# A decoder layer on eight cores: four low weight parts and two q expansions go to other engines, under new hand orders

## The chip, the cores and the metric

One Trainium2 chip, eight cores. Each core runs the same program on its own eight batches; nothing is exchanged between cores. The metric is the device time of the slowest core, in microseconds (us). The engines of a core are TensorE (PE in the profile), ScalarE (ACT), VectorE (DVE), GpSimd (POOL) and SyncE (SP), which here only issues DMAs. Each runs its own list of instructions in order and waits on semaphores.

## What is computed

A decoder layer with three parts, each with a residual and a layer norm behind it, on x of 64 x 128 x 128 in fp32:

```python
x = layernorm(x + self_attention(x))      # 16 heads of 8; chunks of 16 rows: local, and atrous with dilation 3
x = layernorm(x + cross_attention(x, ctx))  # one head of 128 over 77 rows of context
x = layernorm(x + ffn(x))

def ffn(x):                               # 8 experts, all of them for every row; H = 128, F = 512
    router = softmax(x @ w_router); gating = softmax(x @ w_gating / 0.1)
    h = silu(einsum('bsh,ehf->ebsf', x, w_gate)) * einsum('bsh,ehf->ebsf', x, w_up)
    y = einsum('ebsf,efh->ebsh', h, w_down)
    cw = router * gating; cw /= cw.sum(-1) + 1e-9
    return einsum('ebsh,bse->bsh', y, cw)
```

## The kernel before

**Units.** The eight batches of a core are four units (0 to 3) of two batches. Each unit goes through self attention, cross attention and the router. Two sets of buffers and of PSUM banks `pair` (halves A and B) serve units 0 and 2, and units 1 and 3.

**The experts.** They run in 20 slots: unit 0 alone with experts 0 to 3, units 0 and 1 with experts 4 to 7, units 1 and 2 with 0 to 3, units 2 and 3 with 4 to 7, unit 3 with 0 to 3. The slots make 64 steps; each has a `gate` and an `up` (TensorE into one of three banks `ring`), a `silu` (ScalarE), an `h` (VectorE, silu times up), a `high` (ScalarE, h rounded to fp32r), a `low` (GpSimd, what the rounding left) and a `down` (TensorE into `y_ps`). At the end of a slot `y` (VectorE) multiplies `y_ps` by the expert's weights `cwb` and `add` (GpSimd) sums up. Each product of gate, up and down is three fp32r matmuls: high by high, high by low, low by high (lines 629 to 631).

**Weight parts.** The 24 weight blocks of 128 x 512 (8 experts x gate, up, down) need a high part `wH` (ScalarE, `piece` n) and a low part `wL`. Before, all low parts are `lo:n` on GpSimd, line 1132: `wraw` minus `wH`, 1.3 us each. The code has a second way that no order used so far: `lo:n` on TensorE, two matmuls into a bank that is still free (`ident` by `wraw` in fp32, then `nid`, the negative identity, by `wH` in fp32r), and `le:n` on ScalarE, which copies the bank to `wL`. The first gate waits for all `le`.

**Steps of a unit.** `q k vs`: projections; `qe0 qe1`: q spread to a block diagonal by head, one per batch (GpSimd, line 1145; ScalarE has a form of its own with four activations); `sc0 sc1 scl`: scores; `sm0 sm1 sml`: maximum and subtraction; `e0 e1 el`: exponentials; `rs nm0 nm1`: sums and division; `tr0 tr1`: transposes of the probabilities; `av0 av1`: probabilities by V; `oc0 oc1`: copies out; `wo`, `pow1`, `ln1`: output projection and first norm; `x1t qx kv sx ex pt ax pow2 ln2`: cross attention and second norm; `x2t th tl rt cw`: the input of the experts, its high and low parts, and the router. `cs` (SP) stores the router's weights to DRAM and `share` n loads them for slot n into `cwb`, spread over all partitions, 128 KB for each unit of the slot.

**V of units 2 and 3.** Units 0 and 1 pick the rows of V by matmuls (`v0` to `v4`). For units 2 and 3 `vh` (ScalarE) copies V out of PSUM, `vo` (SP) stores it to DRAM, and `vi` (SP) brings it back with 18 DMAs of 64 KB, each a chunk repeated four times; `vm` (ScalarE, line 772, four activations) then masks it by head, and `av0` needs all of it.

**What sets the order.** One string per engine, `ORDER`, written out ahead of time. A token with a colon is a step of a unit (`av0:2`); without one it is the next of its kind, and `down#4` below means the down of number 4, counted from 0. An engine never leaves its order: what stands behind a waiting step waits too. `fill` on TensorE is two matmuls on zeros. The lines of waits that matter here:

```python
if t > 0:
    pe.wait_ge(y_taken, t)                        # down, first step of slot t: y of the slot before
dve.wait_ge(cwb_in[pos], 16 * cwb_parts(n))       # y: the share of its slot
elif at > 0:
    pe.wait_ge(silu_ready, at)                    # up
pe.wait_ge(rest_ready, len(PE_PARTS))             # gate 0: every le
sp.wait_ge(v_stored[k], 16 * g)                   # vi: vo has landed
```

ScalarE needs its table reloaded (`ACT_TABLE_LOAD`) where it changes between exponentials (`e0 e1 el ex cw`) and `silu`; copies need none.

Of the kernel before, what the change touches and what calls it, by code (L numbers as in the profile page):

```python
# [58 lines left out]

ORDER = {  # L60
# [35 lines left out]
    ),  # L96
    "POOL": (
# [3 lines left out]
        "lo:21 low low low low nm1:3 lo:22 x1b:2 add xb:3 pow2:2 low add lo:23 low low low low pow1:3 low low x1b:3 "  # L101
        "low add low low low pow2:3 low low add low low pow3 low add low low low low add low add low low low low low "
        "low low add low add low low pow3 low low low low add low low low add low low low low add low add low low low "
        "add low low add pow3 pow3"
# [1136 lines left out]
```

## Time and profile before

| | |
|---|---|
| time, three runs | 229.01, 229.98, 230.75 us; median 229.98 |
| the profiled execution | 227.38 us; span of its slowest core 225.6 us |
| spans of the eight cores | 218.7 to 225.6 us |
| TensorE busy on the slowest core | 206.0 us, 91% |
| GpSimd, ScalarE, VectorE busy | 176.9, 148.1, 136.2 us |
| DMA | 16.58 MB |

Times in the profile are us from the start of the core's span. "Busy" of TensorE counts pipelined matmuls whose ends are modelled, so it shows where TensorE has work, not how fast it goes. A row of a timeline gives start, duration, engine, line, operation, what it writes and reads, and how often in a row; in brackets the idle time ahead of it and what ended that. The granted clock of TensorE is 1.0 at its higher level (2.4 GHz) and 0.5 at its lower (1.2 GHz).

### The profile page before, as it was taken

The numbers are of one execution on the slowest core, as the hardware profiler recorded it, in microseconds if no ns is written. First come the engines' busy times: TensorE is split into PE (matmuls) and PEld (weight loads), VectorE is DVE, ScalarE is ACT, GpSimd is POOL, SyncE is SP. The second block draws the span as 40 slices with busy tenths as digits, with TensorE's granted clock in tenths as the row PEclk, the third lists the DMA queues.
The fourth block names the chain that finished last, engine by engine and source line by source line (L and its number), as shares of the span: only waits on it lengthen the run. The fifth ranks groups of instructions, "written<-read, shape, count | busy, mean of one in ns | idle before, by whom it ended". The sixth has DMA issues, their size and how long they took to land.

```text
span 225.6 us, 4108 instructions; the slowest of 8 cores (218.7 to 225.6 us)
## 1 busy us (share of the span) xinstructions
PE 206.0 (91%) x1386; PEld 176.0 (78%) x1386; DVE 136.2 (60%) x339; ACT 148.1 (66%) x298; POOL 176.9 (78%) x163
## 2 busy tenths in 40 slices
PE   2999988799999559999999999999999999999990
PEld 2787867679899459787898887877878888899980
DVE  0489998357886463688577738464465454433622
ACT  2356576797879098687759887657956555656422
POOL 2787969979999708889989777867696697968881
PEclk9999999999999959999999999999999999999999
DMA  7999901201222202222220002200001222200001
GB/s 172 280 312 332 334 32 34 54 9 34 27 66 88 87 11 71 50 91 91 92 85 0 0 6 69 91 30 0 1 3 29 50 92 59 99 5 0 4 1 47
DMA packets 13781, 16.58 MB, mean 73 GB/s; under 512 B 2080, under 2 KB 12480, under 8 KB 13760
## 3 DMA queue, kind: packets, MB, share of 16 engines
q1 hardware_dynamic: 13088, 15.09, 22.7%
q10 hardware_dynamic: 528, 0.63, 1.0%
q0 software_dynamic: 144, 0.59, 1.0%
q8 instruction: 11, 0.18, 0.4%
q14 instruction: 10, 0.08, 0.1%
HBM read 15.36 MB, written 0.95 MB: 72 GB/s over the span
## 4 chain that ended last, share of the span: by engine, by line
PE 64%; DVE 10%; SPq 7%; ACT 7%; DMA 5%; POOL 3%; issue 2%; POOLq 0%; ACTq 0%; DVEq 0%
PE ring L629 11%; PE ring L631 11%; PE ring L630 11%; SPq L406 7%; PE y_ps L629 6%; PE y_ps L631 6%; PE y_ps L630 6%; PE pair L581 4%; DMA Vst<-vd 3%; DVE wide L982 3%; DMA xT<-xT_in 1%; DVE Vst L943 1%; PE pair L477 1%; ACT keys L810 1%; DVE smax L952 1%
## 5 line engine op out<-in xcount | busy, mean ns | idle before, releaser
L1171 POOL TENSOR_TENSOR hL<-sh,hH 128x512 fp32r<-128x512 f32 x64 | 82.2, 1299 | 24.1 <-ACT hH L862 23.7
L1052 DVE TENSOR_TENSOR sh<-sh,ring 128x512 f32<-128x512 f32 x64 | 43.8, 685 | 45.0 <-ACT sh L856 25.7
L629 PE MATMUL ring<-x2H,wH 128*128 128x512 f32 (+1 forms) x160 | 58.8, 367 | 0.1
L631 PE MATMUL ring<-x2H,wL 128*128 128x512 f32 (+1 forms) x160 | 55.6, 348 | 0.0
L630 PE MATMUL ring<-x2L,wH 128*128 128x512 f32 (+1 forms) x160 | 55.5, 347 | 0.0
L856 ACT ACTIVATE sh<-ring 128x512 f32<-128x512 f32 x64 | 37.9, 598 | 22.2 <-PE ring L631 14.7
L862 ACT CAST hH<-sh 128x512 fp32r<-128x512 f32 x64 | 38.7, 619 | 9.9 <-DVE sh L1052 9.6
L629 PEld LDWEIGHTS ring<-x2H,wH 128*128 128x128 f32 x160 | 30.3, 189 | 5.5 <-ACT sh L856 1.3
L631 PEld LDWEIGHTS ring<-x2H,wL 128*128 128x128 f32 x160 | 30.2, 189 | 3.9
L630 PEld LDWEIGHTS ring<-x2L,wH 128*128 128x128 f32 x160 | 30.3, 189 | 3.2
L1132 POOL TENSOR_TENSOR wL<-wraw,wH 128x512 fp32r<-128x512 f32 x24 | 30.7, 1300 | 0.0
L629 PE MATMUL y_ps<-hH,wH 128*128 128x512 f32 (+1 forms) x80 | 28.7, 359 | 0.7 <-DVE yexp L1071 0.5
L631 PE MATMUL y_ps<-hH,wL 128*128 128x512 f32 (+1 forms) x80 | 27.8, 347 | 0.0
L630 PE MATMUL y_ps<-hL,wH 128*128 128x512 f32 (+1 forms) x80 | 27.8, 347 | 0.0
L1145 POOL TENSOR_TENSOR wide<-score,pa 128x1152 f32<-128x1152 f32 x8 | 17.4, 2184 | 6.5 <-ACT score L747 6.5
L581 PE MATMUL pair<-wide,Vst 128*128 128x128 f32 x112 | 15.9, 299 | 6.0 <-ACT Vst L772 5.5
L581 PEld LDWEIGHTS pair<-wide,Vst 128*128 128x128 f32 x112 | 14.6, 209 | 6.4 <-issue 5.7
L1071 DVE TENSOR_TENSOR yexp<-y_ps,cwb 128x256 f32<-128x256 f32 (+1 forms) x19 | 10.4, 547 | 12.4 <-PE y_ps L631 7.9
L629 PEld LDWEIGHTS y_ps<-hH,wH 128*128 128x128 f32 x80 | 15.1, 189 | 3.6 <-DVE yexp L1071 1.0
L631 PEld LDWEIGHTS y_ps<-hH,wL 128*128 128x128 f32 x80 | 15.1, 189 | 2.0
L630 PEld LDWEIGHTS y_ps<-hL,wH 128*128 128x128 f32 x80 | 15.1, 189 | 1.6
L848 ACT CAST wH<-wraw 128x512 fp32r<-128x512 f32 x24 | 13.7, 617 | 0.1
(148 smaller groups left out, 334.8 us busy)
## 6 DMA issues: line engine op xcount, KB each, us to landing
wraw<-weights SPq DMA_DIRECT2D x8, 768.0 KB, 15.8
cwb<-cwd SPq DMA_DIRECT2D x32, 128.0 KB
Vst<-vd SPq DMA_DIRECT2D x36, 64.0 KB
selR<-sel POOLq DMA_DIRECT2D x1, 576.0 KB, 7.9
xrow<-x_in SPq DMA_DIRECT2D x4, 128.0 KB, 8.3
pb<-packB ACTq DMA_DIRECT2D x1, 392.0 KB, 5.2
xT<-xT_in SPq DMA_DIRECT2D x3, 128.0 KB, 2.4
out<-ysum SPq DMA_DIRECT2D x3, 128.0 KB, 2.1
```

Source lines behind the costliest of these rows:

```text
L406: sp.dma_start(Vst[k][rows_half(s), U * j:U * (j + 1), :].rearrange("p b d -> p (b d)"), src[s].unsqueeze(0).broadcast_to([QUAD, CHUNK, TO ...
L581: mm(dst, Vst[k][:, U * j + b, :], Pt[k][:, b, j].rearrange("p s x k -> p x s k"), start=j == 0, stop=False)
L629: mm(dst, wH[(slice(None), *w)][:, a:a + P], rh, start=start, stop=False)
L630: mm(dst, wH[(slice(None), *w)][:, a:a + P], rl, start=False, stop=False)
L631: return mm(dst, wL[(slice(None), *w)][:, a:a + P], rh, start=False, stop=stop)
L848: sc.copy(wH[:, n // 3, n % 3, :], wraw[:, n // 3, n % 3, :]).then_inc(piece_hi, 1)
L856: sc.activation(sh[:, n % 4, :], ring[2 * at % 3][:, :], ACT.Silu).then_inc(silu_ready, 1)
L862: sc.copy(hH[:, n % 4, :], sh[:, n % 4, :]).then_inc(hH_ready, 1)
L1052: ve.tensor_tensor(sh[:, at % 4, :], sh[:, at % 4, :], ring[(2 * at + 1) % 3][:, :], ALU.mult)\
L1132: po.tensor_tensor(wL[:, n // 3, n % 3, :], wraw[:, n // 3, n % 3, :], wH[:, n // 3, n % 3, :].bitcast(F32), ALU.subtract).then_inc(piece_ ...
L1145: po.tensor_tensor(Qbd[k][:, b], Qr[k][:, b].rearrange("p j (s k) -> p (j s) k", s=WIN) .unsqueeze(2).broadcast_to([P, n, QUAD, CHUNK]), h ...
L1171: po.tensor_tensor(hL[:, n % 4, :], sh[:, n % 4, :], hH[:, n % 4, :].bitcast(F32), ALU.subtract)\
```

## The change

Only `ORDER` changes.

- `lo:1 lo:3 lo:5 lo:7` leave GpSimd; they go to TensorE, with `le:1 le:3 le:5 le:7` and one `nid:0` on ScalarE.
- `qe1:2` and `qe1:3` leave GpSimd and go to ScalarE.
- TensorE has 9 fills in place of 13.
- All five orders are written anew. Among the differences: TensorE starts with a fill, has two fills and not three behind `k:0`, and `sc0:0` ahead of `q:1`; VectorE takes the `v` steps between the maxima; ScalarE has `ln1:1` behind `vh:2`, `e0:2` behind `silu#4`, and `qe1:3 vh:3` behind `oc0:2 high#7`; SP has `vi:2` ahead of `share#1`, and `vo:3 vi:3` next to each other; TensorE has `down#4 down#5` right ahead of `av0:2` and `kv:3` behind it.

The diff, cut to the beginning of each order, with all of SP:

```diff
     "PE": (
-        "q:0 k:0 fill fill fill vs:0 q:1 sc0:0 sc1:0 scl:0 v0:0 v1:0 k:1 fill fill v2:0 v3:0 sc0:1 vs:1 sc1:1 fill "
-        "v4:0 kv:0 scl:1 av0:0 av1:0 fill v0:1 fill wo:0 v1:1 fill fill v2:1 v3:1 x1t:0 v4:1 qx:0 kv:1 sx:0 av0:1 "
-        "pt:0 ax:0 av1:1 wo:1 x2t:0 fill fill fill rt:0 q:2 k:2 gate up vs:2 gate up gate x1t:1 up gate qx:1 up sx:1 "
-        "kv:2 sc0:2 sc1:2 pt:1 gate scl:2 ax:1 down down up gate up gate x2t:1 down down rt:1 q:3 up gate up gate k:3 "
-        "up down down gate vs:3 kv:3 av0:2 av1:2 down down wo:2 up gate sc0:3 up x1t:2 gate qx:2 up sx:2 sc1:3 scl:3 "
-        "pt:2 gate up gate down down down down up gate up gate up gate up down down gate up ax:2 gate up down gate "
-        "down av0:3 av1:3 x2t:2 up gate down up wo:3 rt:2 down gate up down gate down up gate up x1t:3 down qx:3 gate "
...
+        "fill q:0 k:0 fill fill vs:0 sc0:0 q:1 v0:0 sc1:0 scl:0 k:1 v1:0 vs:1 v2:0 v3:0 fill fill sc0:1 v4:0 kv:0 "
+        "v0:1 sc1:1 scl:1 av0:0 av1:0 v1:1 v2:1 wo:0 v3:1 v4:1 fill fill lo:1 x1t:0 lo:3 qx:0 kv:1 sx:0 av0:1 pt:0 "
+        "ax:0 av1:1 fill lo:5 fill x2t:0 lo:7 wo:1 rt:0 q:2 gate k:2 up gate vs:2 up gate up x1t:1 gate qx:1 kv:2 "
+        "sx:1 up down pt:1 sc0:2 gate up ax:1 sc1:2 scl:2 down gate up x2t:1 down down gate up gate rt:1 q:3 up gate "
+        "up k:3 gate vs:3 down down av0:2 av1:2 up kv:3 wo:2 down gate up down gate up x1t:2 sc0:3 qx:2 down sx:2 "
+        "sc1:3 scl:3 pt:2 gate up ax:2 down down gate up gate down up gate x2t:2 up gate down up gate down down down "
+        "up gate up gate rt:2 av0:3 av1:3 up gate up gate wo:3 down down down down up gate x1t:3 up gate qx:3 up gate "
...
     ),
     "ACT": (
-        "q:0 vh:0 q:1 e0:0 e1:0 el:0 k:1 piece vh:1 piece piece piece e0:1 piece kv:0 piece e1:1 el:1 oc0:0 oc1:0 "
-        "piece piece piece piece ln1:0 x1t:0 piece qx:0 ex:0 piece kv:1 pt:0 piece piece piece oc0:1 oc1:1 ln2:0 th:0 "
-        "x2t:0 piece piece piece cw:0 q:2 silu ln1:1 silu vh:2 x1t:1 silu qx:1 silu ex:1 kv:2 high high high high "
-        "pt:1 e0:2 e1:2 el:2 silu ln2:1 th:1 high x2t:1 silu silu q:3 high high silu cw:1 vm:2 silu vh:3 silu high "
-        "piece high kv:3 oc0:2 piece piece piece piece ln1:2 silu x1t:2 high qx:2 silu ex:2 piece high high e0:3 e1:3 "
-        "el:3 silu silu silu high high silu high pt:2 silu high silu vm:3 high silu silu ln2:2 high th:2 oc0:3 high "
...
+        "q:0 vh:0 q:1 e0:0 k:1 e1:0 el:0 piece piece piece vh:1 piece piece piece kv:0 piece piece piece piece piece "
+        "piece oc0:0 oc1:0 e0:1 e1:1 el:1 piece piece piece nid:0 ln1:0 le:1 x1t:0 qx:0 kv:1 ex:0 le:3 piece pt:0 "
+        "piece piece oc0:1 oc1:1 ln2:0 piece th:0 x2t:0 le:5 le:7 cw:0 q:2 silu silu vh:2 high ln1:1 x1t:1 high silu "
+        "qx:1 silu ex:1 kv:2 high pt:1 qe1:2 silu e0:2 high ln2:1 e1:2 el:2 th:1 silu piece x2t:1 high high silu silu "
+        "q:3 cw:1 vm:2 high silu silu piece oc0:2 high qe1:3 vh:3 kv:3 piece silu ln1:2 high high silu x1t:2 high "
+        "high qx:2 ex:2 pt:2 e0:3 e1:3 el:3 silu piece silu ln2:2 high silu high silu high high th:2 x2t:2 silu silu "
...
     ),
     "DVE": (
-        "k:0 vl:0 sm0:0 sm1:0 sml:0 v0:0 v1:0 rs:0 v2:0 nm0:0 sm0:1 v3:0 tr0:0 v4:0 tr1:0 sm1:1 sml:1 vl:1 rs:1 nm0:1 "
-        "wo:0 v0:1 v1:1 v2:1 v3:1 v4:1 tr0:1 sx:0 pt:0 tr1:1 ax:0 tl:0 wo:1 rt:0 cw:0 h h k:2 h sx:1 pt:1 h sm0:2 "
-        "sm1:2 sml:2 ax:1 y h rs:2 tl:1 nm0:2 h h rt:1 y h k:3 tr0:2 y tr1:2 cw:1 h oc1:2 wo:2 h h sm0:3 y sx:2 h "
...
+        "k:0 vl:0 sm0:0 v0:0 sm1:0 v1:0 sml:0 v2:0 v3:0 rs:0 vl:1 nm0:0 v4:0 tr0:0 tr1:0 sm0:1 v0:1 sm1:1 sml:1 v1:1 "
+        "v2:1 wo:0 rs:1 v3:1 nm0:1 v4:1 tr0:1 sx:0 pt:0 tr1:1 ax:0 tl:0 rt:0 cw:0 wo:1 h h k:2 sx:1 h h pt:1 sm0:2 "
+        "ax:1 sm1:2 h sml:2 y rs:2 tl:1 h nm0:2 tr0:2 h h rt:1 y cw:1 tr1:2 k:3 h y oc1:2 wo:2 h h y h sm0:3 sx:2 "
...
     ),
     "POOL": (
-        "qe0:0 qe1:0 qe0:1 pz:0 qe1:1 nm1:0 lo:0 lo:1 lo:2 lo:3 xb:0 pz:1 nm1:1 pow1:0 xb:1 lo:4 lo:5 lo:6 lo:7 x1b:0 "
-        "lo:8 lo:9 pow2:0 lo:10 lo:11 lo:12 pow1:1 qe0:2 qe1:2 x1b:1 xb:2 lo:13 lo:14 lo:15 low low low low pow2:1 "
-        "lo:16 lo:17 low pz:2 nm1:2 low qe0:3 low add low lo:18 qe1:3 pow1:2 add lo:19 lo:20 low low low low pz:3 add "
...
+        "qe0:0 qe1:0 qe0:1 qe1:1 pz:0 nm1:0 xb:0 lo:0 lo:2 lo:4 lo:6 pz:1 pow1:0 nm1:1 lo:8 lo:9 lo:10 x1b:0 pow2:0 "
+        "lo:11 lo:12 lo:13 xb:1 pow1:1 lo:14 lo:15 low qe0:2 lo:16 x1b:1 low lo:17 pow2:1 low low pz:2 nm1:2 low low "
+        "qe0:3 low lo:18 lo:19 xb:2 low pow1:2 lo:20 add low add add low low x1b:2 low pow2:2 low low low low pz:3 "
...
     ),
     "SP": (
-        "xl:1 xr:0 xl:0 cs:0 vo:2 share share vi:2 share cs:1 share vo:3 share xr:1 vi:3 share share share cs:2 share "
-        "share share share cs:3 store share share share share share share share share store store store"
+        "xl:0 xl:1 xr:0 cs:0 vo:2 share vi:2 share share xr:1 share cs:1 share vo:3 vi:3 share share share cs:2 share "
+        "share cs:3 share share share share share store share share share share share store store store"
     ),
```

## Rows read from the trace of the kernel before

**Rows 1.** The list of cores: span, mean granted clock of TensorE.

```profile
core 1: 225.6 us, clock 0.983
...
core 3: 222.9 us, clock 0.990
...
core 5: 218.7 us, clock 0.993
```

**Rows 2.** Stages of core 1: length; busy (instructions) of PE, PEld, DVE, ACT, POOL; clock; DMA.

```profile
20.00:30.00 10.00, 9.43 (x93) 8.32 (x90) 9.69 (x16) 7.24 (x21) 8.51 (x7) 1.00 0.86 292
...
50.00:76.00 26.00, 25.79 (x239) 23.76 (x238) 20.53 (x45) 19.08 (x40) 25.43 (x21) 1.00 0.23 56
88.00:140.00 52.00, 51.86 (x323) 42.35 (x322) 36.32 (x96) 40.37 (x75) 44.25 (x41) 1.00 0.19 54
```

**Rows 3.** Timeline of core 1, the DMA issues of SP: `vo:2`, `vi:2`.

```profile
52.06 0.34 SPq L392 DMA_DIRECT2D vd<-x  x1
...
53.99 18.63 SPq L406 DMA_DIRECT2D Vst<-vd  x18
```

**Rows 4.** Timeline of core 1: ScalarE's `vm:2`, VectorE's `y#2`, TensorE's `av0:2`.

```profile
78.77 2.77 ACT L772 ACTIVATE Vst<-Vst,pa 128x576 f32<-128x576 f32 x4 [5.59 <-DMA Vst<-vd]
...
80.19 0.42 DVE L1071 TENSOR_TENSOR yexp<-y_ps,cwb 128x256 f32<-128x256 f32 x1 [4.50 <-DMA cwb<-cwd]
...
81.69 3.33 PE L581 MATMUL pair<-wide,Vst 128*128 128x128 f32 x14 [5.47 <-ACT Vst L772]
```

**Rows 5.** Timelines of `vm:2` on core 5 and of `av0:2` on core 3.

```profile
73.29 2.78 ACT L772 ACTIVATE Vst<-Vst,pa 128x576 f32<-128x576 f32 x4 [0.74 <-DMA Vst<-vd]
...
80.32 1.80 PE L581 MATMUL pair<-wide,Vst 128*128 128x128 f32 x14 [1.23 <-ACT Vst L772]
```

**Rows 6.** Stages: core 1 (clock, DMA share, GB/s), core 5, core 1 in the hole.

```profile
58.00:64.00 6.00, 1.00 0.19 24
...
58.00:64.00 6.00, 1.00 0.30 95
...
80.00:82.00 2.00, 0.32 (x1) 0.35 (x2) 1.80 (x3) 1.98 (x4) 0.00 (x0) 0.50 0.00 0
```

**Rows 7.** Timeline of core 1: fills, `q:1`, `sm0:0`, `x2t:0`; last, core 3's `vs:0`.

```profile
5.75 3.17 PE L706 MATMUL y_ps<-idle 128*128 128x512 f32 x6
...
9.90 0.65 PE L503 MATMUL pair<-xT,pa 128*128 128x288 f32 x2
...
11.93 0.69 DVE L952 TENSOR_REDUCE smax<-ring 128x32 f32<-128x512 f32 x1 [1.09 <-PE ring L477]
...
44.04 0.44 PE L614 MATMUL pair<-pb,x 128*128 128x128 f32 x2 [0.19 <-ACT x L731]
...
10.49 1.23 PE L515 MATMUL pair<-pb,xT 128*128 128x128 f32 x4 [2.52 <-DMA pb<-packB]
```

**Rows 8.** Timeline of core 1, ScalarE: `k:1`, three pieces, a table load, `silu#0`, `ln1:1`.

```profile
15.45 2.02 ACT L756 ACTIVATE keys<-pair,bkq,pa 128x288 f32<-128x288 f32 x4
...
45.65 1.66 ACT L848 CAST wH<-wraw 128x512 fp32r<-128x512 f32 x3
...
48.63 1.28 ACT L856 ACT_TABLE_LOAD   x1
49.92 0.60 ACT L856 ACTIVATE sh<-ring 128x512 f32<-128x512 f32 x1
50.42 0.87 ACT L731 ACTIVATE keys<-keys,shift,rstd 128x128 f32<-128x128 f32 x2
```

**Rows 9.** Timeline of core 1, TensorE: first and last matmul of two downs.

```profile
65.84 0.36 PE L629 MATMUL y_ps<-hH,wH 128*128 128x256 f32 x1
...
67.24 0.28 PE L631 MATMUL y_ps<-hH,wL 128*128 128x256 f32 x1
```

**Rows 10.** Timeline of core 2: SP's `vo:3`, ScalarE's `vm:3`.

```profile
81.46 0.47 SPq L392 DMA_DIRECT2D vd<-x  x1
...
104.64 2.78 ACT L772 ACTIVATE Vst<-Vst,pa 128x576 f32<-128x576 f32 x4 [0.19 <-DMA Vst<-vd]
```

More of the change, by code:

```diff
@@ L61 @@
     "PE": (
[5 rows of a table removed]
-        "pt:2 gate up gate down down down down up gate up gate up gate up down down gate up ax:2 gate up down gate "
-        "down av0:3 av1:3 x2t:2 up gate down up wo:3 rt:2 down gate up down gate down up gate up x1t:3 down qx:3 gate "
-        "up gate sx:3 up down pt:3 down gate down up gate ax:3 up down gate down up gate up gate down up down gate up "
-        "yt x2t:3 gate down down up gate up down gate up gate down up gate down down up rt:3 gate down up gate down "
-        "up gate up down gate up gate up down down gate up down gate up gate up down down gate down up gate up down "
@@ L72 @@
-        "gate up gate yt up gate down down down up gate up down gate up down gate up gate down up gate down down up "
-        "gate up down down gate up gate up down down gate up gate up gate down down up yt gate up gate down up down "
-        "gate up down down down down yb yt"
[5 rows of a table added]
+        "sc1:3 scl:3 pt:2 gate up ax:2 down down gate up gate down up gate x2t:2 up gate down up gate down down down "
+        "up gate up gate rt:2 av0:3 av1:3 up gate up gate wo:3 down down down down up gate x1t:3 up gate qx:3 up gate "
@@ new lines @@
+        "down sx:3 down up pt:3 down down gate up gate up gate up gate ax:3 down up gate down up gate down down up "
+        "gate yt x2t:3 up gate down up gate rt:3 down down down up gate up gate up down gate down up down gate up "
+        "gate up down gate up gate up down down gate up down down gate up gate up gate down down up gate up down gate "
+        "down up gate up yt gate up gate down down down down up gate up gate up gate up gate down down down down up "
+        "gate up gate down up gate up gate up down down down gate up gate up down down gate up yt gate up down gate "
@@ L75 @@
+        "up down gate up down down down down yb yt"
     ),
     "ACT": (
-        "q:0 vh:0 q:1 e0:0 e1:0 el:0 k:1 piece vh:1 piece piece piece e0:1 piece kv:0 piece e1:1 el:1 oc0:0 oc1:0 "
-        "piece piece piece piece ln1:0 x1t:0 piece qx:0 ex:0 piece kv:1 pt:0 piece piece piece oc0:1 oc1:1 ln2:0 th:0 "
-        "x2t:0 piece piece piece cw:0 q:2 silu ln1:1 silu vh:2 x1t:1 silu qx:1 silu ex:1 kv:2 high high high high "
-        "pt:1 e0:2 e1:2 el:2 silu ln2:1 th:1 high x2t:1 silu silu q:3 high high silu cw:1 vm:2 silu vh:3 silu high "
@@ L81 @@
-        "piece high kv:3 oc0:2 piece piece piece piece ln1:2 silu x1t:2 high qx:2 silu ex:2 piece high high e0:3 e1:3 "
-        "el:3 silu silu silu high high silu high pt:2 silu high silu vm:3 high silu silu ln2:2 high th:2 oc0:3 high "
-        "x2t:2 silu cw:2 high high silu silu high ln1:3 x1t:3 silu high qx:3 silu high ex:3 silu high pt:3 silu high "
-        "high silu silu high high silu high silu ln2:3 high silu th:3 x2t:3 silu high silu silu high high high fin "
-        "silu silu high cw:3 silu high high silu silu high high silu silu high high silu silu high high silu high "
@@ L86 @@
-        "silu silu high silu high high silu silu high high silu silu high silu fin high silu high high silu silu high "
-        "high silu silu high high silu silu high high silu silu high high silu high silu high fin fin"
+        "q:0 vh:0 q:1 e0:0 k:1 e1:0 el:0 piece piece piece vh:1 piece piece piece kv:0 piece piece piece piece piece "
[3 rows of a table added]
+        "q:3 cw:1 vm:2 high silu silu piece oc0:2 high qe1:3 vh:3 kv:3 piece silu ln1:2 high high silu x1t:2 high "
+        "high qx:2 ex:2 pt:2 e0:3 e1:3 el:3 silu piece silu ln2:2 high silu high silu high high th:2 x2t:2 silu silu "
@@ new lines @@
+        "high vm:3 high silu silu piece oc0:3 high high silu silu high ln1:3 x1t:3 high silu silu qx:3 high high ex:3 "
+        "cw:2 silu silu high pt:3 silu high high silu high silu high silu silu high ln2:3 th:3 high silu x2t:3 silu "
+        "high cw:3 silu high silu high high silu high silu fin high silu silu high high silu high silu high silu high "
+        "silu silu high high silu silu high high silu silu high high silu silu high silu high silu high high silu "
+        "silu high silu high silu high silu high high silu silu high silu high high silu high silu silu high high "
@@ L88 @@
+        "silu high fin fin fin"
     ),
     "DVE": (
[6 rows of a table removed]
[6 rows of a table added]
     ),
     "POOL": (
[3 rows of a table removed]
[L101 to L104, printed above, removed]
+        "qe0:0 qe1:0 qe0:1 qe1:1 pz:0 nm1:0 xb:0 lo:0 lo:2 lo:4 lo:6 pz:1 pow1:0 nm1:1 lo:8 lo:9 lo:10 x1b:0 pow2:0 "
@@ new lines @@
+        "lo:11 lo:12 lo:13 xb:1 pow1:1 lo:14 lo:15 low qe0:2 lo:16 x1b:1 low lo:17 pow2:1 low low pz:2 nm1:2 low low "
+        "qe0:3 low lo:18 lo:19 xb:2 low pow1:2 lo:20 add low add add low low x1b:2 low pow2:2 low low low low pz:3 "
+        "nm1:3 add lo:21 lo:22 lo:23 low low low xb:3 low pow1:3 add low x1b:3 add low low low low add low low pow2:3 "
+        "low low low pow3 low low add low low low low add low low low low add low low add low low low low add low low "
+        "low low low low add low low low low low add low add pow3 low low add low low low add low add pow3 pow3"
```

6 rows, old and new, of the table ORDER are left out of this document.

## Prediction

> **What bounds the kernel now.** I read the list of the cores first, then the busy time by stage, then the timelines around the one hole in it. The slowest core takes 225.6 us, the fastest 218.7 us, though all run the same program [rows 1]. By stage, TensorE is busy 25.79 of 26 us between 50 and 76 and 51.86 of 52 us between 88 and 140 [rows 2], and so on nearly to the end: that work is dense, and only a shorter start, a smaller hole or less TensorE work can shorten it. Two stretches are not dense: the start, where VectorE is busy 9.69 of 10 us [rows 2], and a hole at 76 to 82 us. In the hole core 1 waits for the V of unit 2. SP stores it (`vo:2`) at 52.06, issues `share#0` and `share#1`, and from 53.99 the 18 copies of `vi:2`, whose issue alone takes 18.63 us [rows 3]. They have landed at 78.77, after ScalarE has stood still for 5.59 us; `vm:2` takes 2.77 us, and `av0:2` starts at 81.69, at half clock [rows 4, 6]. On core 5 the same gather has landed by 73.29 [rows 5], and that core ends 6.9 us sooner: the slowest core is the one whose gather is late. The stretches 58 to 64 show it: core 5 moves 95 GB/s, core 1 moves 24 [rows 6].
>
> **The sum's basis.** The profiled execution took 227.38 us, 1.8 more than its span. The three runs shown have a median of 229.98, 2.6 above it; I make the sum on the profiled execution and put the difference on the median.
>
> **What the order leaves alone.** Ahead of `av0:2` TensorE has 10 gates, 9 ups and 6 downs in both orders; only `kv:3` goes behind it. So the change doesn't fill the hole with more work. It can move the hole earlier, and change what ends it.
>
> **Start to `vo:2`.** The PE order has one fill fewer between `k:0` and `vs:0`: two of six matmuls that took 3.17 us, 1.06 us. `q:1`, 0.65 us, goes behind `sc0:0`. The first maximum of the scores, which waits for TensorE at 11.93, then comes about 1.4 us sooner [rows 7], 0.3 below the two together because the expansion on GpSimd then ends about as late. From there VectorE is nearly full [rows 2] and its work up to the end of unit 0 is the same, in another order, so the 1.4 us stay, and `x2t:0` comes at 42.6 in place of 44.04 [rows 7]. From `x2t:0` to `vo:2` ScalarE is the queue: three pieces (1.66 us), the table load (1.28), and `ln1:1` (0.87) stand ahead of `vh:2` [rows 8]. Two `le` copies take the place of the pieces (by the 0.55 us of each piece, 1.1) and `ln1:1` goes behind. That is 1.4 us less, of which I take 0.9, since gates 0 and 1 and `q:2` then set part of it. Together 2.3 us sooner. Bounds: 0, if `vs:0` waits for its weights as on core 3 (until 10.49 [rows 7]), and 2.8, if all of it holds.
>
> **The four low parts.** Each is one fp32 and one fp32r matmul of 512 columns. The fp32 form is not in the trace at this width: seven fp32 matmuls of 128 columns (14 records) take 1.80 us [rows 5], so 512 columns take 1.03 us by columns, and an `lo` some 1.3 us. Four are 5.2 us of TensorE in a stretch where four fills, eight matmuls or 4.2 us by the row of the first ones [rows 7], go, and where VectorE is the limit; so I cost them at 0. Their cover is thin at `lo:3`, which stands between `x1t:0` and `qx:0`: at most 0.6 us, if it is not hidden behind the copy of `x1T`. GpSimd sheds four parts and two expansions; it sets neither the start nor the hole, so I give that nothing.
>
> **What ends the hole.** `share#1` now stands behind `vi:2` on SP, and TensorE's order has `down#4 down#5` ahead of `av0:2`. `down#4` waits for `y#1`, and `y#1` for `share#1`. So the wait is a new one: VectorE stands at `y#1` with `cw:1`, `tr1:2`, `k:3` and `h#8` queued behind it, and TensorE at `down#4`. The bytes ahead of the end of `share#1` are those that stood ahead of the end of V before, so I put `share#1` where V landed, 26.7 us after `vo:2` [rows 3, 4]. V itself comes one share sooner, by 128 KB at 95 GB/s 1.4 us [rows 6], as `share#2` landed 1.4 us behind V (80.19 against 78.77 [rows 4]). Then `y#1` takes 0.5, the two downs 1.4 (12 matmuls from 65.84 to 67.24 [rows 9]), and `av0:2` starts 1.9 us after the landing; before it was 2.92 us [rows 4]. Gain 1.0. `kv:3`, now behind, costs 0.6. Upper bound of cost: a share that takes 5 us, as the slow stretch of core 1 held back two shares' worth of data for 10 us, brings `y#1` 3.6 us later.
>
> **The clock.** `av0:2` took 3.33 us at a granted clock of 0.50, the lower level, 1.2 GHz, against 1.80 at the higher, so the hole costs 1.5 us more than it lasts. After 1.23 us of idling on core 3 the clock had not fallen [rows 4 to 6]. The hole that I expect, 2.3 us, is between: half, a gain of 0.8 (0 to 1.5).
>
> **The slow stretch of the queue.** With one share instead of two ahead of V it may shrink by up to half of its 10 us. The nearest row is core 5, where the rate is full from 58 on [rows 6]. I take 0.8 us (0 to 5; beyond 3 TensorE's own order is the limit).
>
> **ScalarE.** It takes `qe1:2` and `qe1:3`, 2.0 us each by the four activations of `k:1`, which have the same width [rows 8]. And its functions alternate more ahead of `vm:2`: `silu#4` now comes before `e0:2 e1:2 el:2`, so two more table loads, 2.6 us [rows 8]. Both lie ahead of `vm:2`, in the time in which ScalarE waited 5.59 us for V on core 1, though only for 0.7 on core 5 [rows 4, 5]. So a late core hides them and a fast one pays: for core 5 I get `av0:2` near 76.5, no gain. After the hole `qe1:3`, `vh:3` and `kv:3` hold `silu#10` back, and `qx:2`, `sx:2` and `pt:2` stand with less work between them (before six gates lay between `pt:2` and `ax:2`, now one). I give this 1.2 us of new TensorE waits (0 to 3).
>
> The Trainium skill, ScalarE: Activation LUTs, What ACT_TABLE_LOAD costs, adds a drain of about 1.4 us to each switch of table. The row speaks against it here: the load at 48.63 takes 1.28 us and the silu behind it starts at once. By the rule two more switches would cost 5.3 us and not 2.6.
>
> **Sum.** -2.3 -1.0 +0.6 -0.8 -0.8 +1.2 = -3.1 us: 224.3 for the profiled execution, 226.9 on the median. All bounds on the good side together are cut off by the fast cores, which gain nothing (core 5: 218.7 + 1.2 = 219.9; core 3, whose start can't come sooner than by `q:1`: 222.9 - 0.65 - 1.23 for its own wait + 1.2 = 222.2): between 3.4 and 5.7 us at most.
>
> **Rivals.** *The gather is no longer late anywhere.* If the slow stretch belonged to the shares, V and `share#1` come before TensorE gets there, and the slowest core is like core 3: 222.2 + 1.8 = 224.0. If the 2.6 us up to the median are late gathers too, the median comes to the same place, 222.5 to 225.5. For it: in the slow 6 us core 1 moved 24 x 6 = 144 KB [rows 6], about one share. Against: one share still stands in front.
>
> *ScalarE eats it.* Its added 4.6 us ahead of `vm:2` are not hidden, and more than 1.2 us of waits come behind: -3.1 + 1.5 to 3.5, 228.4 to 230.4. For it: the idle time on core 5. The drain of the skill's page would be one way to it, with 2.7 us more: 229.6; on what the trace shows it has a chance of 1 in 20 inside this case.
>
> *The second gather becomes the wait (slower).* `vo:3` comes after `oc0:2 high#7 qe1:3` instead of closely behind `vm:2`, while `vm:3` keeps about its place (one `high` later). On core 2 the second gather needed 23.2 us from `vo:3` and `vm:3` still waited 0.19 us for it [rows 10]. I get 21.4 us of room after the change, though with fewer shares directly ahead, without which it should need 17 to 20.5. If it takes the 26.7 us of the first, `vm:3` is late by 5.3, of which 1 is covered, and the clock falls again: +5.8 - 3.1 = +2.7, 232.7. It decides from a need of some 22.4 us on.
>
> **How the numbers follow.** A change under 1% (2.3 us) can't be told from none in this kernel. Chances: the forecast 0.45, the early gather 0.17, ScalarE 0.24, the second gather 0.14. The forecast's own spread is 225 to 229, a quarter of it within 1%; with that, faster by over 1% is 0.17 + 0.34 + 0.04 = 0.55, slower 0.12, and 0.33 in between. The range goes from the middle of the early gather, 223.0, to short of the second gather's price, 231.5.
>
> **What would show it.** Right: `vo:2` near 49.8; TensorE's hole in front of `down#4` and not of `av0:2`, ended by `y#1`, which waits for `cwb`; a spread of the cores under 5 us; more table loads before `vm:2`. Wrong: `vo:2` no sooner than 51.5 (the start), a hole at `av0:2` ended by `vm:2` after ScalarE's own queue, a wait of `vm:3` over 1 us, or TensorE under 51 of 52 us behind the hole.

## The result, and the profile of the changed kernel

The changed kernel takes 226.87 us (median of 4 runs, 225.56 to 227.31), the kernel before 229.7 beside it (229.01 to 230.75): a ratio of 0.9893, with a 95% interval of 0.9844 to 0.9942. In later groups of runs, on the chips that the record numbers 13, 11 and 1 (it has no number for the first), the same two kernels stand further apart (0.981 and 0.985, below). In some runs two or more cores show a granted clock near 0.9 or below and the time is several per cent longer (two of twelve in a_cw, 236.6 and 237.4 us): the ratios leave such runs out, the medians don't.

The list of the cores after: span, mean granted clock.

```profile
core 0: 224.8 us, clock 0.963
core 1: 222.9 us, clock 0.974
...
core 5: 220.7 us, clock 0.985
```

The spread fell from 6.9 to 4.1 us, but every core's clock is lower than its own was before (core 1: 0.983 in [rows 1]). The stages of core 1, with the columns of [rows 2]:

```profile
50.00:76.00 26.00, 24.97 (x230) 22.50 (x229) 20.63 (x50) 25.10 (x49) 21.64 (x18) 1.00 0.26 77
58.00:64.00 6.00, 5.91 (x74) 5.45 (x73) 5.22 (x17) 5.94 (x10) 4.72 (x7) 1.00 0.29 92
80.00:82.00 2.00, 1.99 (x15) 1.68 (x14) 1.20 (x5) 2.00 (x5) 1.79 (x2) 1.00 0.08 28
88.00:140.00 52.00, 52.00 (x283) 43.32 (x282) 33.50 (x85) 36.55 (x69) 42.66 (x40) 0.95 0.14 45
```

Three things are new. The slow stretch of the DMA queue is over by 58 us (92 GB/s in 58 to 64, before 24 [rows 6]; 89 to 95 on all cores), though core 7 still moves only 20 GB/s in 54 to 58; the hole is gone (1.99 of 2 us in 80 to 82, at full clock); and ScalarE, 19.08 of 26 us busy between 50 and 76 before, is now 25.10 busy. The timeline of core 1 shows the same chain as [rows 3, 4], and last `vm:3` behind the second gather:

```profile
43.15 0.44 PE L614 MATMUL pair<-pb,x 128*128 128x128 f32 x2
...
50.12 0.34 SPq L392 DMA_DIRECT2D vd<-x  x1
50.65 0.65 SPq L433 DMA_DIRECT2D cwb<-cwd  x1
51.86 10.56 SPq L406 DMA_DIRECT2D Vst<-vd  x18
...
71.89 0.41 DVE L1071 TENSOR_TENSOR yexp<-y_ps,cwb 128x256 f32<-128x256 f32 x1
...
72.74 2.76 ACT L772 ACTIVATE Vst<-Vst,pa 128x576 f32<-128x576 f32 x4
...
75.71 1.73 PE L581 MATMUL pair<-wide,Vst 128*128 128x128 f32 x14
...
82.64 0.35 SPq L392 DMA_DIRECT2D vd<-x  x1
...
105.07 2.77 ACT L772 ACTIVATE Vst<-Vst,pa 128x576 f32<-128x576 f32 x4
```

`vm:2` and `av0:2` have no bracket: neither waits for DMA, and on the other seven cores they don't either (`vm:2` at 71.92 to 75.22, `av0:2` at 74.90 to 78.20). On core 1 `vi:2` is issued in 10.6 us in place of 18.6. Only `y#1` waits for its share, on five cores, most on core 7:

```profile
73.95 0.42 DVE L1071 TENSOR_TENSOR yexp<-y_ps,cwb 128x256 f32<-128x256 f32 x1 [2.08 <-DMA cwb<-cwd]
```

That is nearly hidden: `av0:2` on core 7 starts at 75.98 without a bracket, 3.34 us after `vm:2`, on core 1 2.97 us after it. What fills ScalarE before `vm:2` shows in its timeline on core 1: the expansion `qe1:2` (L765), and a `silu` between two table loads that the kernel before had not.

```profile
57.23 1.82 ACT L765 ACTIVATE wide<-score,pa 128x288 f32<-128x288 f32 x4
59.07 1.28 ACT L856 ACT_TABLE_LOAD   x1
60.37 0.60 ACT L856 ACTIVATE sh<-ring 128x512 f32<-128x512 f32 x1
60.98 1.28 ACT L799 ACT_TABLE_LOAD   x1
```

The lower clock comes in whole stretches behind the old hole. Core 0 of the changed kernel, two stages and three matmuls in the second:

```profile
107.00:123.00 16.00, 16.00 (x85) 14.27 (x84) 8.78 (x21) 9.75 (x20) 13.90 (x14) 0.82 0.14 49
161.00:177.00 16.00, 16.00 (x63) 13.26 (x63) 5.78 (x9) 8.10 (x14) 11.14 (x10) 0.82 0.28 90
...
164.72 0.43 PE L630 MATMUL y_ps<-hL,wH 128*128 128x512 f32 x1
164.98 0.43 PE L631 MATMUL y_ps<-hH,wL 128*128 128x512 f32 x1
165.24 0.43 PE L629 MATMUL ring<-x2H,wH 128*128 128x512 f32 x1
```

The matmuls of 512 columns follow each other every 0.26 us; at full clock it is 0.23 (starts at 104.67, 104.89 and 105.12 on the same core). As an estimate by these two paces, 32 us hold some 123 matmuls that take 28.3 us at full clock: about 4 us lost on the slowest core. TensorE was 16.00 of 16 us busy in both stretches, 7.00 of 7 ahead of the first and 38.00 of 38 between them, so no idling brought it. Cores 0 to 3 show the two stretches at the same times, though `vo:2` is 3.3 us apart on cores 0 and 3. In the kernel before, core 1 had 1.00 in the same two stretches.

### The profile page after: what moved, and what is told of

The parts are those of the page before. It is cut to its first block, busy times and chain, and to the rows that moved or that the text cites. A ratio compares the mean times of both kernels' runs of the same rounds, so it can differ in the third digit from the quotient of the medians.

```text
span 224.8 us, 4131 instructions; the slowest of 8 cores (220.7 to 224.8 us)
## 1 busy us (share of the span) xinstructions
PE 211.9 (94%) x1390; PEld 179.6 (80%) x1390; DVE 136.9 (61%) x339; ACT 154.0 (68%) x311; POOL 166.9 (74%) x157
## 3 DMA queue, kind: packets, MB, share of 16 engines
q1 hardware_dynamic: 13088, 15.09, 21.4%
## 4 chain that ended last, share of the span: by engine, by line
PE 75%; DVE 9%; ACT 8%; DMA 4%; issue 2%; POOL 1%; ACTq 0%; POOLq 0%; DVEq 0%
PE ring L629 13%; PE ring L631 12%; PE ring L630 12%; PE y_ps L629 7%; PE y_ps L630 6%; PE y_ps L631 6%; PE pair L581 5%; DMA pb<-packB 4%; DVE wide L982 2%; DVE Vst L943 2%; PE ring L477 1%; PE pair L477 1%; DVE keys L965 1%; ACT L856 1%; ACT sh L856 1%
## 5 line engine op out<-in xcount | busy, mean ns | idle before, releaser
L631 PE MATMUL ring<-x2H,wL 128*128 128x512 f32 (+1 forms) x160 | 56.5, 353 | 0.0
L630 PE MATMUL ring<-x2L,wH 128*128 128x512 f32 (+1 forms) x160 | 56.5, 353 | 0.0
L631 PEld LDWEIGHTS ring<-x2H,wL 128*128 128x128 f32 x160 | 30.9, 193 | 4.0
L630 PEld LDWEIGHTS ring<-x2L,wH 128*128 128x128 f32 x160 | 30.9, 193 | 3.5
L629 PE MATMUL y_ps<-hH,wH 128*128 128x512 f32 (+1 forms) x80 | 29.6, 370 | 0.6 <-DVE yexp L1071 0.5
L1132 POOL TENSOR_TENSOR wL<-wraw,wH 128x512 fp32r<-128x512 f32 x20 | 25.1, 1279 | 0.0
L1145 POOL TENSOR_TENSOR wide<-score,pa 128x1152 f32<-128x1152 f32 x6 | 13.0, 2186 | 8.9 <-ACT score L747 8.9
L1122 POOL TENSOR_TENSOR rstd<-vareps,minus_half 128x2 f32<-128x2 f32 x12 | 8.4, 702 | 14.7 <-DVE vareps L913 14.6
L581 PE MATMUL pair<-wide,Vst 128*128 128x128 f32 x112 | 15.0, 288 | 0.0
L581 PEld LDWEIGHTS pair<-wide,Vst 128*128 128x128 f32 x112 | 13.8, 199 | 0.3 <-DVE wide L982 0.2
```

The lines of the kernel that those rows point to most:

```text
L581: mm(dst, Vst[k][:, U * j + b, :], Pt[k][:, b, j].rearrange("p s x k -> p x s k"), start=j == 0, stop=False)
L629: mm(dst, wH[(slice(None), *w)][:, a:a + P], rh, start=start, stop=False)
L630: mm(dst, wH[(slice(None), *w)][:, a:a + P], rl, start=False, stop=False)
L631: return mm(dst, wL[(slice(None), *w)][:, a:a + P], rh, start=False, stop=stop)
L1122: po.tensor_tensor(rs, var, minus_half[:, :], ALU.pow).then_inc(sem_, 1)
L1132: po.tensor_tensor(wL[:, n // 3, n % 3, :], wraw[:, n // 3, n % 3, :], wH[:, n // 3, n % 3, :].bitcast(F32), ALU.subtract).then_inc(piece_ ...
```

## The experiments

All ran later, in three groups of four, each beside runs of the kernel before (medians 227.63, 227.46 and 227.45 us), with 6 to 12 runs each but for the first, which has one. So ratios can be set against each other across the groups.

**1. The kernel before, unchanged (b_same).**

> The kernel before, unchanged, for a profile on the same chip as the next three. The question of all four is where the granted clock of 0.81 comes from, which the changed kernel shows in two or three stretches between 100 and 200 us on every core, and the kernel before nowhere in its first profile. Theory A (a dense run without the hole in front of av0:2 brings it): no 0.81 here on the cores with a hole of over 3 us, mean clock between 92 and 200 us 1.00. Theory B (it belongs to the new orders): 1.00 as well. Theory C (it belongs to the chip or the hour): 0.94 to 0.98 between 92 and 200 us, here too.

227.57 us, spans 218.0 to 225.8. Clock 0.978 to 1.0. `vm:2` waits for DMA 4.31, 3.08, 4.67 and 2.29 us on cores 1, 2, 5 and 7, and 0 to 1.45 on the others: late and timely gathers side by side, as in [rows 4, 5].

**2. The changed kernel, unchanged, twice (a_same, a_ctrl).**

> The changed kernel again. A and B: 0.94 to 0.98 between 92 and 200 us on most cores, ratio 0.985 to 0.992. C: whatever the profile of the kernel before shows on this chip; if that is 1.00 here, then 1.00 and a ratio of 0.96 to 0.97.

223.39 us, ratio 0.9808 (0.9776 to 0.9839); clock 0.994 to 0.999. That is theory C for the clock, but less of a gain than its 0.96 to 0.97.

> The changed kernel again, beside the three others of this group. If the gain is that the first gather of V lands before ScalarE reaches vm:2, the ratio to the kernel before is 0.978 to 0.985 as in the group before, with no wait of vm:2 for a DMA on any core, and the y near 141 us waits 1 to 3.5 us for its share on about half of the cores. If the granted clock of 0.81 in the stretches behind 104 us, seen on the first chip, comes with the new orders, the ratio is 0.987 to 0.992 and those stretches are here again.

223.63 us, ratio 0.9846 (0.9805 to 0.9888); clock 0.986 to 1.0. The stretches at 0.81 and 0.82 are not there, though TensorE is as dense (core 0 of a_same: 16.00 of 16 us at 1.00 in the same two stretches). So neither the new orders nor a dense TensorE alone brings them; that the chip or the hour does is what is left, and wasn't shown. The trace of a_same has a cost that the first runs had too (five cores of eight there as well, 1.96 to 3.16 us). Core 6, its SP and VectorE rows:

```profile
128.11 1.72 SPq L412 DMA_DIRECT2D cwd<-cwT  x4
132.71 2.93 SPq L433 DMA_DIRECT2D cwb<-cwd  x4
...
141.01 0.42 DVE L1071 TENSOR_TENSOR yexp<-y_ps,cwb 128x256 f32<-128x256 f32 x1 [3.50 <-DMA cwb<-cwd]
...
141.97 0.41 PE L688 MATMUL y_ps<-pb,ysum 128*128 128x128 f32 x2 [1.93 <-DVE ysum L1073]
```

`cs:2` goes out at 128.11, in b_same on the same core at 123.65, because `cw:2` now stands behind `ex:3` on ScalarE. Its share lands late, and TensorE is busy 4.07 of 6 us between 138 and 144. Five of eight cores of a_same wait so (1.37 to 3.50 us), and core 0, which doesn't, is the fastest (217.7).

**3. The hole alone, taken out of the kernel before (b_half).** Half of the bytes: `vi` fetches the V of one of a unit's two batches. The other batch then works on an old V, and its result is wrong; only the time is of use.

```diff
-  sp.dma_start(Vst[k][rows_half(s), U * j:U * (j + 1), :]..., src[s].unsqueeze(0).broadcast_to([QUAD, CHUNK, TOKU]))
+  sp.dma_start(Vst[k][rows_half(s), U * j:U * j + 1, :]..., src[s][:, 0:P].unsqueeze(0).broadcast_to([QUAD, CHUNK, P]))
```

> The kernel before, but vi fetches V of only the first batch of each of the units 2 and 3: half the bytes, the same 18 copies; the second batch then uses an old V. V lands some 6 us sooner, so the hole in front of av0:2 closes on every core. A: the clock of 0.81 appears between 92 and 200 us, and of the up to 5.5 us of the hole only 1 to 3 come back in the time, ratio 0.985 to 0.995. B: the clock stays at 1.00, every core ends like the fastest did (218 to 220 us), ratio 0.965 to 0.975.

222.87 us, ratio 0.9796 (0.9767 to 0.9824): as fast as the changed kernel, with the clock of theory B (0.993 to 0.998) and a ratio between the two ranges. The hole is gone on all cores, though the slow stretch is not (core 1 moves 43 GB/s in 58 to 64): half of the bytes land in time all the same. Core 1:

```profile
73.37 2.76 ACT L772 ACTIVATE Vst<-Vst,pa 128x576 f32<-128x576 f32 x4
...
76.34 1.73 PE L581 MATMUL pair<-wide,Vst 128*128 128x128 f32 x14
```

**4. The changed kernel with its gather held back (a_late).** One more wait in `vi:2`, behind the one for `vo:2`.

```diff
+  if u == SETS:
+      sp.wait_ge(gate_done, 5)
```

> The changed kernel, but vi:2 also waits for gate#4, so that the gather begins some 6 us later and a hole of 4 to 6 us opens on every core. A: the clock goes back to 1.00 between 92 and 200 us, and the time is within 2 us of the changed kernel's, ratio 0.985 to 1.0. B: the clock stays at 0.94 to 0.98 and the hole adds in full, ratio 1.005 to 1.02.

227.92 us, ratio 1.0023 (0.9995 to 1.005), between the two ranges: the whole gain is gone with this one wait. On core 0 `vi:2` starts at 58.42, in the changed kernel at 51.1 to 54.3 on its eight cores. `share#1`, behind `vi:2` on SP, is held back with it, and the hole is back (core 0; the line numbers are two higher here):

```profile
75.22 2.77 ACT L774 ACTIVATE Vst<-Vst,pa 128x576 f32<-128x576 f32 x4 [2.79 <-DMA Vst<-vd]
...
76.64 0.42 DVE L1073 TENSOR_TENSOR yexp<-y_ps,cwb 128x256 f32<-128x256 f32 x1 [5.08 <-DMA cwb<-cwd]
...
77.17 0.55 PE L631 MATMUL y_ps<-hH,wH 128*128 128x256 f32 x1 [3.13 <-issue]
...
79.87 2.02 PE L583 MATMUL pair<-wide,Vst 128*128 128x128 f32 x14
```

`vm:2` waits for V, but it is not what TensorE waits for: TensorE stands 3.13 us at `down#4`, until `y#1` has its share, and goes on from there to `av0:2` at a lower clock (0.63 in 76 to 80). `y#1` waits 4.85 to 5.69 us on all eight cores. This is the hole that the prediction described, ended by `share#1`.

Experiment 3 says that a gather in time is worth the whole gain in the old orders; experiment 4 says that the new orders lose it when V and `share#1` come late. That a_late ends just at the kernel before follows from the size of the wait put in (`av0:2` starts at 78.0 to 81.7 us, in the kernel before at 76.2 to 81.7). That the rest of the change adds up to about nothing is read from experiments 2 and 3, which come to the same time.

**5. The kernel before with SP's swap alone (b_swap).**

```diff
-  vo:2 share share vi:2 share
+  vo:2 share vi:2 share share
```

> The kernel before with one swap in SP's order: vi:2 ahead of share#1, nothing else. Theory 1, the order on SP alone closes the hole: V lands some 1.4 us or more sooner, vm:2 waits less than 1 us for it on every core, vm:2 starts at 72 to 74 us, and the ratio to before is 0.978 to 0.985, as with half of the gather's bytes. Theory 2, the change needed its earlier vo:2 (1.9 us) and its longer ScalarE queue as well: vm:2 still waits 1.5 to 3 us on the late cores, ratio 0.988 to 0.995. Theory 3, share#1 now ends the hole: y#1 waits for cwb for 2 us or more and down#4 with it, ratio 0.99 to 1.00.

231.96 us, ratio 1.0214 (1.0177 to 1.0251): slower, by the mechanism of the third theory and beyond its range. V lands sooner: on the cores where `vm:2` still waits for it, at most 22.7 us after `vo:2` (core 4), before 26.7 on core 1 [rows 3, 4]. `share#1` behind it is late in its stead. Core 0:

```profile
74.68 2.77 ACT L772 ACTIVATE Vst<-Vst,pa 128x576 f32<-128x576 f32 x4 [0.99 <-DMA Vst<-vd]
...
75.99 0.43 DVE L1071 TENSOR_TENSOR yexp<-y_ps,cwb 128x256 f32<-128x256 f32 x1 [4.86 <-DMA cwb<-cwd]
76.52 0.55 PE L629 MATMUL y_ps<-hH,wH 128*128 128x256 f32 x1 [3.19 <-issue]
...
82.57 1.73 PE L581 MATMUL pair<-wide,Vst 128*128 128x128 f32 x14
```

The bracket of the matmul says "issue", but it is the first `down` of the next slot, and the row above, for which it waits, ends 0.1 us ahead of it. The granted clock falls with this hole too, to 0.60 between 76 and 84, hence `av0:2` at 82.57. On core 0 `share#1` comes 23.4 us after `vo:2` (52.59), and VectorE is at `y#1` 18.5 us after it. On core 7 of the changed kernel it comes 23.9 us after `vo:2` (50.01), but VectorE gets to `y#1` only 21.9 us after it. The transfer takes as long; the new orders ask for it 3.4 us later, counted from `vo:2`.

**6. `cw:2` sooner, two placings (a_cw, a_cw2).** In a_cw behind `oc0:3` on ScalarE, in a_cw2 one `high` later, with `rt:2` sooner on VectorE in both.

```diff
ACT, a_cw2:
-  piece oc0:3 high high silu silu high ln1:3 ... ex:3 cw:2 silu
+  piece oc0:3 high cw:2 high silu silu high ln1:3 ... ex:3 silu
DVE, a_cw2:
-  y tr1:3 h h oc1:3 wo:3 h h y h h rt:2 sx:3 pt:3 cw:2 h y
+  y rt:2 tr1:3 h h oc1:3 wo:3 h cw:2 h y h h sx:3 pt:3 h y
```

> The changed kernel with cw:2 some 14 us earlier on ScalarE (behind oc0:3 and not behind ex:3) and rt:2 and cw:2 earlier on VectorE, so that cs:2 and share#8 can be issued near 115 to 120 us and not near 128 to 133. Theory 1, the late share is a cost of the change: the y near 141 us no longer waits for cwb, TensorE is busy 12 of 12 us between 135 and 147 on every core, and the slowest core is 1.5 to 2.5 us sooner than in the unchanged new orders of this group (ratio to before 0.970 to 0.975). Theory 2, that wait is paid back elsewhere: the two more table loads on ScalarE (2.6 us) or the next share (y near 160 or 175 us) take its place, and the time is within 0.7 us of the unchanged new orders.

> The changed kernel with the router weights of unit 2 sooner, in gaps that the trace shows: rt:2 on VectorE ahead of tr1:3 (its matmuls end at 107.8), cw:2 on ScalarE between the first and second high behind oc0:3 (two gaps of 2.0 us there, for the two more table loads of 1.28 us), cw:2 on VectorE ahead of the y near 119.7. So cs:2 is issued near 119 and not 128. If the late share of the y near 140 us is a cost of its own: that wait is gone, no wait of TensorE over 0.5 us takes its place between 108 and 147, and the slowest core is 1.5 to 2.5 us sooner than the unchanged new orders, 0.972 to 0.978 to the kernel before. If ScalarE and VectorE have no room there in truth (as the other placing showed), 0.985 or more.

226.51 and 226.07 us, ratios 0.9953 (0.9924 to 0.9982) and 0.9938 (0.991 to 0.9966). The wait of `y` near 141 us is gone in both, and both are slower than the unchanged new orders: a_cw fits neither of its theories, a_cw2 the last case of its expectation. In a_cw ScalarE stands 2.94 us at `cw:2` for VectorE, and TensorE is busy 29.15 of 32 us between 108 and 140 (core 0). In a_cw2 that wait is gone, but TensorE loses 1.45 of 8 us from 120 on. I put that down to the second table load, which delays `silu`, and to `cw:2` on VectorE, which takes long; neither was tested by itself. VectorE's steps of `cw:2` on core 0, and GpSimd's instruction beside them:

```profile
120.26 0.15 DVE L1038 TENSOR_TENSOR lrec<-lsum 128x2 f32<-128x2 f32 x1
120.44 1.24 DVE L1039 SCALAR_TENSOR_TENSOR csum<-lrec,csum 128x2 f32<-128x2 f32 x1
...
120.39 1.28 POOL L1171 TENSOR_TENSOR hL<-sh,hH 128x512 fp32r<-128x512 f32 x1 [0.28 <-ACT hH L862]
```

A step on 128 x 2 elements, 0.16 us elsewhere, takes 1.24 and ends with GpSimd's.

**7. `qe1:2` and `qe1:3` back on GpSimd (a_pool).**

```diff
ACT:
-  pt:1 qe1:2 silu ... high qe1:3 vh:3
+  pt:1 silu ... high vh:3
POOL:
-  low qe0:2 lo:16 ... qe0:3 low lo:18
+  low qe0:2 qe1:2 lo:16 ... qe0:3 qe1:3 low lo:18
```

> The changed kernel with qe1:2 and qe1:3 back on GpSimd. ScalarE loses 2.0 us ahead of vm:2 and as much behind it. If ScalarE's queue alone sets vm:2 in the new orders, vm:2 comes up to 2 us sooner, until V or share#1 is late again (vm:2 waits for V 0.5 to 1.5 us, or y#1 for its share 1 to 3): the kernel is 0 to 1 us faster, 0.980 to 0.985. If the two expansions on ScalarE are a gain, GpSimd's later qe1 holds sc1:2 or sc1:3, or its lows hold downs: 1 to 3 us slower, 0.988 to 0.998.

No ratio: all six runs took 242.75 to 244.24 us, and in the profiled one four cores are at a granted clock of 0.81 from 92 us to the end. The other four have spans of 223.1 to 224.3 us, against 218.1 to 222.3 in a_ctrl. Their reason is plain (core 2; the line numbers are one higher here):

```profile
73.17 1.63 DVE L1035 TENSOR_TENSOR lgp<-lg 128x16 f32<-128x16 f32 x1
...
74.92 2.01 DVE L1039 TENSOR_TENSOR lrec<-lsum 128x2 f32<-128x2 f32 x1
76.96 1.19 DVE L1040 SCALAR_TENSOR_TENSOR csum<-lrec,csum 128x2 f32<-128x2 f32 x1
...
78.39 1.00 DVE L1042 TENSOR_TENSOR cw<-lgp,crec 128x16 f32<-128x16 f32 x1
...
72.58 4.33 POOL L1146 TENSOR_TENSOR wide<-score,pa 128x1152 f32<-128x1152 f32 x2
76.87 1.27 POOL L1172 TENSOR_TENSOR hL<-sh,hH 128x512 fp32r<-128x512 f32 x1
...
81.13 1.83 PE L582 MATMUL pair<-wide,Vst 128*128 128x128 f32 x14 [3.11 <-DVE wide L983]
```

`vm:2` came no sooner (72.94). `cw:1` on VectorE took 6.6 us (73.07 to 79.64) in place of 2.9 at most in the changed kernel, for the two expansions and the `low` behind them were on GpSimd meanwhile; `tr1:2` stood behind it, and `av1:2` waited 3.1 us for that, on all eight cores alike. The expectation had a loss, but not by this way. In the changed kernel only `qe0:3` stands beside `cw:1`. The kernel before has `qe1:3` on GpSimd as well, but later (81.80 on core 5), behind a `lo`; so it is this place, not the engine alone, that costs.

**8. Two table loads fewer ahead of `vm:2` (a_tab).**

```diff
ACT:
-  qe1:2 silu e0:2 high ln2:1 e1:2 el:2 th:1 silu
+  qe1:2 e0:2 high ln2:1 e1:2 el:2 silu th:1 silu
DVE:
-  sm1:2 h sml:2 y
+  sm1:2 sml:2 h y
```

> The changed kernel with silu#4 behind el:2 on ScalarE and h#4 behind sml:2 on VectorE, which takes two table loads (2.6 us) out of ScalarE's queue ahead of vm:2. If ScalarE's queue sets vm:2 and the gather has room, vm:2 comes 1.5 to 2.6 us sooner, av0:2 too, and the kernel is 1 to 2.5 us faster than the unchanged new orders (0.974 to 0.980). If the data are just in time now, vm:2 or y#1 waits for DMA by about what ScalarE saves, and the time stays within 0.7 us (0.982 to 0.988); if silu#4 then holds up#5 back, 1 us slower.

228.01 us, ratio 1.0006 (0.9982 to 1.003): 1.6 to 2% slower than the new orders, where the last case of the expectation had 1 us. `vm:2` came later, at 75.25 to 79.72. The row of waits of TensorE on core 2 between 58 and 72:

```profile
PE ring L629 <- ACT sh L856: 3.1, 1, 3.1
```

`silu#4`, now behind `el:2`, holds a bank of `ring`; in a_ctrl the same wait on core 2 is 0.2 us. The two loads are the price for freeing that bank in time.

**9. The four low parts back on GpSimd, two placings (a_lo, a_lo2).** Both drop `nid` and `le` and take 11 fills.

```diff
POOL, new orders:
-  xb:0 lo:0 lo:2 lo:4 lo:6 pz:1 pow1:0 nm1:1 lo:8 lo:9 lo:10 x1b:0 ...
POOL, a_lo:
+  xb:0 lo:0 lo:1 lo:2 lo:3 lo:4 lo:5 lo:6 lo:7 pz:1 pow1:0 nm1:1 lo:8 lo:9 lo:10 x1b:0 ...
POOL, a_lo2:
+  xb:0 lo:0 lo:1 lo:2 lo:3 pz:1 pow1:0 lo:4 nm1:1 lo:5 lo:6 lo:7 x1b:0 lo:8 ...
```

> The changed kernel with lo:1, lo:3, lo:5 and lo:7 back on GpSimd (four of 1.3 us, 5.2 us more of it), without nid and the four le on ScalarE, and with two of the fills put back on TensorE. If the four low parts are worth nothing where they stand: within 0.8 us of the unchanged new orders, and vo:2 within 0.5 us. If they are a gain: GpSimd comes to its first low, or to the low parts of later experts, up to 5 us later and holds downs and gates back, 1 to 4 us slower. If they are a cost: ScalarE without five of its copies (2.8 us) comes to cw:0 and vh:2 sooner, vo:2 1 to 2 us earlier, and the kernel is 0.5 to 2 us faster.

229.42 us, ratio 1.0082 (1.0047 to 1.0117): a larger loss than the expectation had. Core 0: eight `lo` in a row put `pow1:0` to 34.41, in a_ctrl 31.25, and TensorE waits 5 us for `ln1:0`.

```profile
22.58 9.91 POOL L1132 TENSOR_TENSOR wL<-wraw,wH 128x512 fp32r<-128x512 f32 x8
...
34.41 0.71 POOL L1122 TENSOR_TENSOR rstd<-vareps,minus_half 128x2 f32<-128x2 f32 x1
...
36.43 0.69 PE L595 MATMUL pair<-pb,keys 128*128 128x128 f32 x2 [5.01 <-ACT keys L731]
```

> The changed kernel with the four low parts on GpSimd in a gentler order: four low parts ahead of pz:1 as in the unchanged new orders, the further ones in the gaps of 1 to 2.6 us that GpSimd has between 30 and 51 us. If what cost 5.8 us in the other placing was the queue ahead of pow1:0 and not the low parts themselves, this one stays within 0.8 us of the unchanged new orders (0.981 to 0.988 to the kernel before) and vo:2 comes at 50 to 51.5 us. If GpSimd can't take them at all, x2t:0 comes 2 to 5 us later and the kernel is at 0.99 to 1.01.

224.78 us, ratio 0.9894 (0.986 to 0.9929); the interval overlaps that of a_ctrl (0.9805 to 0.9888) but not that of a_same (0.9776 to 0.9839), and the ratio is a little over the first case's 0.981 to 0.988. So the four parts on TensorE and ScalarE are worth between nothing and 1%; `vo:2` comes at 49.6 to 53.3 us, as in a_ctrl (49.6 to 53.3). No version beat the new orders.

## Why the prediction was right, and where it was not

The time forecast was 226.9 and 226.87 came. That they agree so closely is luck: the forecast's mechanism for the hole did not come about, a larger gain came from the hole, and a clock that I had not thought of took much of it back in those runs (some 4 us, by estimate).

**Start.** Forecast 2.3 us (0 to 2.8) up to `vo:2`, at 49.8: 50.12 on core 1, 1.9 sooner. `x2t:0` came 0.9 sooner and not 1.4. On cores 0 and 4 the forecast's bound of 0 came about: `vs:0` waits 2.02 and 1.82 us for its weights, and `vo:2` comes no sooner (52.60 and 52.22).

**What ends the hole: the step that failed.** I put `share#1` where V had landed, 26.7 us after `vo:2`, and wrote that VectorE would stand at `y#1` and TensorE at `down#4`. Both times in that were off. The share came 23.9 us after `vo:2` on core 7, and no later on the other cores that waited. And I left out when `y#1` is due. Before, VectorE gets to it 18.5 us after `vo:2` without a wait (core 1):

```profile
70.54 0.41 DVE L1071 TENSOR_TENSOR yexp<-y_ps,cwb 128x256 f32<-128x256 f32 x1
```

After, it gets there 21.8 us after `vo:2` on core 1 (71.89): 1.9 us of the difference are the earlier `vo:2`, 1.4 a later `y#1`, with more work on ScalarE ahead of it. In the same way `vm:2` is due 22.6 us after `vo:2` on every core, before 21.1. So VectorE waited 2.1 us at most and TensorE next to nothing. The mechanism is real: b_swap shows it, with 4.86 and 3.19 us, and a_late, with 5.08 and 3.13. The rival "the gather is no longer late anywhere", to which I gave 0.17, is what came, and its own price, 222.5 to 225.5, is met in the later runs (223.39 and 223.63).

**Slow stretch and clock of the hole.** Forecast 0.8 and 0.8; both were put too small. The slow stretch ended by 58 us on every core and not at 64 as on core 1 before [rows 6]. By b_swap, one share fewer ahead of V does most of that: the swap alone brought the latest V from 26.7 (25.8 in b_same) to 22.7 us after `vo:2`. Why the queue is slow there stays open; with half of the bytes it was about as long (b_half). `av0:2` took 1.73 us in place of 3.33 [rows 4]. From a core of b_same that was late to the slowest one of a_same, the end of `av0:2` comes 6.0 us sooner (core 5, 80.80 + 3.32; core 7, 76.39 + 1.73).

**ScalarE.** The two more loads are there, 1.28 us each, and the fast cores pay, as forecast: the best `av0:2` was 75.39 in b_same and 75.44, 75.48 and 74.94 on cores 4, 6 and 0 of a_same, so nearly the whole earlier start is used up. By ScalarE: Activation LUTs, What ACT_TABLE_LOAD costs, in the Trainium skill, each switch has a drain of about 1.4 us more. The trace again disagrees: the load at 59.07 ends at 60.35 and the `silu` starts at 60.37, and the expansion ahead of the load ends at 59.05.

**New waits behind the hole.** Forecast 1.2 us (0 to 3), from ScalarE's `qe1:3`. The size fits, the place does not: from the end of `av0:2` to the end of the kernel cores 0, 2 and 3 of a_same need 141.0 to 141.1 us (core 0: 217.7 - 76.66) and the cores of b_same 140.7 to 142.5, so nothing there. Cores 4 to 7 of a_same need 143.4 to 143.8, and what they have more is the late share behind `cs:2` (2.89 to 3.50 us). I had not asked what else hangs on `cw:2`.

**Four low parts at 0.** Fits a_lo2 within 1%. A `lo` on TensorE takes 1.3 us (1.02 and 0.80, overlapping), as estimated. **GpSimd's relief at 0.** Too simple: where an expansion stands on GpSimd beside `cw:1`, it costs VectorE 3.7 us and TensorE 3.1 (a_pool).

**The second gather.** Forecast 21.4 us of room from `vo:3` to `vm:3`; it was 22.4 (105.07 - 82.64 on core 1). V came 22.8 us after `vo:3` on core 3, a wait of 0.23, and 23.7 us on core 4 of a_same, a wait of 1.15, of which TensorE lost 1.07. So the rival came about in a small way on single cores, past the 1 us that I had named as a sign, and did not decide: the slowest core of a_same has no such wait.

**The clock at 0.82.** No step of the forecast; some 4 us on the slowest core, by estimate. Without it the first runs would have come to about the time of the later ones. The kernel before took some 2 us longer beside them than it did later, and why is open.
